# Chunk inverses kept as stacked 64x64 blocks and multiplied in 64x64 TensorE tiles, in a gated delta-rule and expert kernel

**Trace summary.** How to read it: one execution, slowest core, us unless ns; L and a number is a source line. 1 busy time by engine, 2 the same in 40 slices (tenths; PEclk the granted TensorE clock), 3 DMA queues, 4 the chain that set the end, 5 groups by cost and what they waited for, 6 DMA issues and landing times.

```text
span 491.4 us, 12428 instructions; the slowest of 8 cores (488.0 to 491.4 us)
## 1 busy us (share of the span) xinstructions
PE 401.6 (82%) x4234; PEld 328.6 (67%) x4234; DVE 412.6 (84%) x982; ACT 375.9 (76%) x935; POOL 300.6 (61%) x317
## 2 busy tenths in 40 slices
PE   0757789996789757899999999999999999997663
PEld 0635578885677545678777877777877877785541
DVE  2367889998999477999999999999999999987541
ACT  2863468788576547899899999999999989988630
POOL 2953287675650154563788988988898896474201
PEclk9986799999999789999999999999999999999965
DMA  8997327554400213302305235325432200000000
GB/s 220 308 333 239 87 87 257 181 185 153 170 2 2 59 30 107 109 14 97 66 2 151 45 108 151 55 97 153 73 110 52 51 2 2 2 2 1 2 1 23
DMA packets 11406, 46.56 MB, mean 95 GB/s; under 512 B 1320, under 2 KB 3792, under 8 KB 7248
## 3 DMA queue, kind: packets, MB, share of 16 engines
q1 hardware_dynamic: 10048, 41.05, 26.5%
q0 software_dynamic: 1296, 4.72, 5.6%
HBM read 50.19 MB, written 0.29 MB: 103 GB/s over the span
## 4 chain that ended last, share of the span: by engine, by line
issue 26%; POOL 19%; DMA 11%; DVE 4%; PE 3%; ACT 2%; POOLq 1%; DVEq 0%; ACTq 0%
DMA w_hi<-in_wattn 10%; POOL y_rms L1121 3%; POOL E_strict_beta L1072 3%; POOL identity_beta L1064 3%; POOL k_weighted L1088 2%; POOL k_weighted_hi L1089 2%; POOL M_lo L1107 1%; POOL y_unit L1127 1%; DVE conv L77 1%; POOL A_lo L1101 1%; POOL w_lo L1055 1%; DVE neg_P L1384 1%; DMA decay_rows<-decay_scratch 1%; POOL y L1115 1%; PE b_shared L1691 1%
## 5 line engine op out<-in xcount | busy, mean ns | idle before, releaser
L1215 ACT CAST X_XT<-b_X 128x512 f16<-128x512 f32 x192 | 114.4, 596 | 15.4 <-PE b_X L1602 13.0
L313 POOL TENSOR_TENSOR expert_lo<-expert_raw,expert_hi 128x512 f16<-128x512 f32 x64 | 80.5, 1269 | 44.2 <-ACT expert_hi L371 43.9
L1384 DVE TENSOR_TENSOR neg_P<-b_P,level_masks 128x256 f16<-128x256 f32 x192 | 76.1, 397 | 16.9 <-PE b_P L1589 14.4
L562 DVE TENSOR_TENSOR hidden_lo<-hidden,hidden_hi 128x256 f16<-128x256 f32 x64 | 48.3, 754 | 17.2 <-ACT hidden_hi L394 16.8
L1602 PE MATMUL b_X<-neg_P,X_XT 128*128 128x128 f16 x320 | 53.2, 220 | 8.4 <-DVE neg_P L1384 8.3
L1589 PE MATMUL b_P<-X_XT,A_hi 128*128 128x128 f16 (+1 forms) x384 | 51.3, 215 | 7.6 <-DVE neg_P L1384 3.8
L387 ACT ACTIVATE hidden<-hid_ps,b 128x256 f32<-128x256 f32 x64 | 30.4, 475 | 33.1 <-PE hid_ps L720 23.1
L1602 PE MATMUL b_X<-X_XT,neg_P 128*128 128x128 f16 x320 | 52.9, 219 | 0.0
L1115 POOL TENSOR_TENSOR y<-o_chunk,silu_z 128x256 f32<-128x256 f32 x16 | 11.6, 726 | 60.8 <-DVE o_chunk L1419 60.8
L371 ACT CAST expert_hi<-expert_raw 128x512 f16<-128x512 f32 x64 | 38.5, 610 | 12.6 <-DMA expert_raw<-in_wffn 12.6
L1055 POOL TENSOR_TENSOR w_lo<-w_raw,w_hi 128x512 f16<-128x512 f32 x36 | 41.4, 1162 | 8.5 <-DMA w_hi<-in_wattn 8.3
(11 more groups left out here) (279 smaller groups left out, 1453.6 us busy)
## 6 DMA issues: line engine op xcount, KB each, us to landing
expert_raw<-in_wffn SPq DMA_DIRECT2D x16, 1024.0 KB, 7.0
w_raw<-in_wattn SPq DMA_DIRECT2D x16, 1024.0 KB, 8.2
w_hi<-in_wattn POOLq DMA_DIRECT2D x9, 512.0 KB, 5.5
decay_rows<-decay_scratch SPq DMA_DIRECT2D x16, 256.0 KB, 5.4
w_lo<-in_x SPq DMA_DIRECT2D x1, 1792.0 KB, 21.6
level_masks<-in_nmask SPq DMA_DIRECT2D x1, 448.0 KB, 11.1
small_inputs<-in_small SPq DMA_DIRECT2D x1, 265.0 KB, 4.9
x_tok<-in_x SPq DMA_DIRECT2D x1, 256.0 KB, 3.0
```

The costliest lines, as they stand in the source:

```text
L313: g.tensor_tensor(wl[:, u % (2 * ERING), cols], raw[:, u % URING, cols], wh[:, u % (2 * ERING), cols], ALU.subtract).then_inc(s_lo, 1)
L562: v.tensor_tensor(gl[:, n % IC], g32[n % GRING][:], gh[:, n % IC], ALU.subtract).then_inc(s_gl, 1)
L1215: a.copy(XX[(k + 1) % 2][:, u], b_X[:, u]).then_inc(s_X[ch], 1)
L1384: v.tensor_tensor(nP[:, 2 * ch:2 * ch + 2, 0:width(k)], src, S["nmask"][:, k:k + 1, 0:width(k)].to_broadcast([P, 2, width(k)]), ALU.mult). ...
```

**Timings so far.**

| | before |
|---|---|
| time, three runs | 497.88, 497.63, 495.27 us; median 497.63 |
| profiled execution, span of the slowest core | 491.4 us (cores 488.0 to 491.4); the page gives no other time for it |
| busy, share of the span | VectorE 412.6 us (84%), TensorE 401.6 (82%), ScalarE 375.9 (76%), GpSimd 300.6 (61%) |
| costliest groups | copy to X_XT 114.4 us, mask to neg_P 76.1 us, level products to b_X 53.2 + 52.9 us, to b_P 51.3 us |
| chain that ended last | issue 26%, GpSimd 19%, DMA 11% |

**Reference program.**

```python
xn = layernorm(x)
qkv = xn @ W_qkv.T; conv = silu(causal_conv4(qkv))          # 16 key heads, 32 value heads, 128 wide
q, k = l2norm(...), l2norm(...)
def step(state, inp):                                       # 256 tokens, one by one
    q_t, k_t, v_t, b_t, d_t = inp
    state = state * d_t
    delta = (v_t - k_t @ state) * b_t
    state = state + outer(k_t, delta)
    return state, q_t @ state
s = (rmsnorm(o * silu(z)) * norm_w) @ W_out.T
g = silu(mixture_of_8_experts(xn))
return x + s * g
```

**Modification.** A level below the last only couples tokens inside one half of the chunk, so the two 64x64 diagonal blocks are kept one above the other: `X_XT`, `neg_P`, the masks and the bank `b_P` lose half their columns, and `b_X` becomes two banks, one for each chunk. Each 128x128 level product becomes two 64x64 ones, one for the top 64 partitions and one for the bottom 64. After the level before the last, ScalarE also copies the two diagonal blocks to `XT_final`; the last level makes only the off-diagonal block. GpSimd clears the empty corner of the three `XT_final` buffers once, and the first mask takes two operations instead of one.

```diff
@@ -608,6 +612,8 @@
                     dve.wait_ge(s_c2, 64)
                     v.tensor_copy(S["id16"][:].rearrange("p (n t) -> p n t", n=4),
                                   ident[:].unsqueeze(1).to_broadcast([P, 4, P])).then_inc(s_id, 1)
+                    for h in HALVES:
+                        v.tensor_copy(S["idhalf"][h], ident[h, h].unsqueeze(1).to_broadcast([HB, 4, HB])).then_inc(s_id, 1)
                     v.tensor_copy(S["nmask"][:], S["nmask32"][:]).then_inc(s_id, 1)
                 if head_part(n):
                     head_hi(*head_part(n))
...
@@ -853,8 +859,9 @@
         Mh = ring("M_hi", [P, 4, P], F16)
         Ml = ring("M_lo", [P, 4, P], F16)
-        XX = [sb(f"X_XT{i}", [P, 4, 2, P], F16) for i in range(2)]
-        nP = sb("neg_P", [P, 4, P], F16)
+        XX = [sb(f"X_XT{i}", [P, 4, 2, HB], F16) for i in range(2)]
+        nP = sb("neg_P", [P, 4, HB], F16)
+        idhalf = S["idhalf"]
         XF = ring("XT_final", [P, 4, P], F16)
         Rh = sb("R_hi", [P, 2, P], F16)
...
@@ -877,8 +884,8 @@
         def bank(name, shape, dt=F32):
             return c.enter_context(nc.psum_tensor(name, shape, dt))
-        b_P = bank("b_P", [P, 4, P])
-        b_X = bank("b_X", [P, 4, 2, P])
+        b_P = bank("b_P", [P, 4, HB])
+        b_X = [bank(f"b_X{i}", [P, 4, 2, HB]) for i in range(2)]
         b_s = bank("b_s", [P, 4, P])
         shared = [bank("b_shared0", [P, 512]), S["raw_ps"][1], S["raw_ps"][0], bank("b_shared3", [P, 512])]
...
@@ -1034,6 +1040,10 @@
         @block.gpsimd
         def _(pool):
             g = nc.gpsimd
+
+            for i in range(RING):
+                g.memset(XF[i][BOTTOM, :, 0:HB], 0.0).then_inc(s_XF0, 1)
+            pool.wait_ge(s_XF0, RING)
             def head_hi(x):
...
@@ -1212,10 +1222,14 @@
                 ready(act, s_Z[ch], x.j * NLEV + k)
                 u = slice(2 * ch, 2 * ch + 2)
                 if k < NLEV - 1:
-                    a.copy(XX[(k + 1) % 2][:, u], b_X[:, u]).then_inc(s_X[ch], 1)
+                    a.copy(XX[(k + 1) % 2][:, u], b_X[ch][:, 0:2]).then_inc(s_X[ch], 1)
+                    if k == NLEV - 2:
+                        spare(act, s_dd[ch], x.j, RING)
+                        for h in HALVES:
+                            ins = a.copy(XF[x.p][h, u, h], b_X[ch][h, 0:2, 1, :])
+                        ins.then_inc(s_XFd[ch], 1)
                 else:
-                    spare(act, s_dd[ch], x.j, RING)
-                    a.copy(XF[x.p][:, u], b_X[:, u, 1, :]).then_inc(s_X[ch], 1)
+                    a.copy(XF[x.p][TOP, u, BOTTOM], b_X[ch][TOP, 0:2, 0, :]).then_inc(s_X[ch], 1)
             def right_side(x, ch):
...
@@ -1374,15 +1388,19 @@
             def mask(x, k, ch):
                 n = x.j * NLEV + k
+                u = slice(2 * ch, 2 * ch + 2)
                 spare(dve, s_Z[ch], n)
                 if k == 0:
                     ready(dve, s_Ah, x.j)
-                    src = four(Ah[x.p])[:, :, ch, :]
-                else:
-                    ready(dve, s_P[ch], x.j * (NLEV - 1) + (k - 1))
-                    src = b_P[:, 2 * ch:2 * ch + 2, 0:width(k)]
-                v.tensor_tensor(nP[:, 2 * ch:2 * ch + 2, 0:width(k)], src,
-                                S["nmask"][:, k:k + 1, 0:width(k)].to_broadcast([P, 2, width(k)]), ALU.mult).then_inc(s_nP[ch], 1)
+                    for h in HALVES:
+                        ins = v.tensor_tensor(nP[h, u, :], four(Ah[x.p])[h, :, ch, h],
+                                              S["nmask"][h, 0:1, :].to_broadcast([HB, 2, HB]), ALU.mult)
+                    ins.then_inc(s_nP[ch], 1)
+                    return
+                ready(dve, s_P[ch], x.j * (NLEV - 1) + (k - 1))
+                h, n_h = (slice(0, P), P) if k < NLEV - 1 else (BOTTOM, HB)
+                v.tensor_tensor(nP[h, u, :], b_P[h, u, :], S["nmask"][h, k:k + 1, :].to_broadcast([n_h, 2, HB]),
+                                ALU.mult).then_inc(s_nP[ch], 1)
             def residual(x, ch):
...
@@ -1584,10 +1602,13 @@
                 take_level(x, P_bank_before[ch][k])
                 ready(pe, s_X[ch], x.j * NLEV + (k - 1))
-                cols = width(k)
                 for w in range(2):
-                    last = mm(b_P[:, 2 * ch + w, 0:cols], Ah[x.p][:, unit(ch, w), :], XX[k % 2][:, 2 * ch + w, 0, 0:cols],
-                              start=True, stop=True)
+                    u, mat = 2 * ch + w, Ah[x.p][:, unit(ch, w), :]
+                    if k < NLEV - 1:
+                        for h in HALVES:
+                            last = mm(b_P[h, u, :], mat[h, h], XX[k % 2][h, u, 0, :], start=True, stop=True)
+                    else:
+                        last = mm(b_P[BOTTOM, u, :], mat[TOP, BOTTOM], XX[k % 2][TOP, u, 0, :], start=True, stop=True)
                 last.then_inc(s_P[ch], 1)
             def level_X(x, k, ch):
...
@@ -1595,28 +1616,34 @@
                 ready(pe, s_nP[ch], x.j * NLEV + k)
                 if k == 0:
                     spare(pe, s_X[ch], x.j * NLEV)
-                    mm(b_X[:, 2 * ch:2 * ch + 2].rearrange("p u a t -> p (u a t)"), id16[:, 0:P], id16[:],
-                       start=True, stop=False, skip_group_check=True)
-                for u in range(2 * ch, 2 * ch + 2):
-                    side = lambda a: b_X[:, u, a, :]
-                    grow = lambda a, lhs, rhs: mm(side(a), lhs, rhs, start=False, stop=True, skip_group_check=True)
+                    mm(b_X[ch][:, 0:2].rearrange("p u a t -> p (u a t)"), id16[:, 0:P],
+                       idhalf[:].rearrange("p n t -> p (n t)"), start=True, stop=False, skip_group_check=True)
+                if k == NLEV - 1:
+
+                    ready(pe, s_XFd[ch], x.j)
+                for w in range(2):
+                    u, xx = 2 * ch + w, XX[k % 2]
+                    grow = lambda h, a, lhs, rhs: mm(b_X[ch][h, w, a, :], lhs, rhs, start=False, stop=True, skip_group_check=True)
                     if k == 0:
-                        grow(0, nP[:, u, :], id16[:, 0:P])
-                        last = grow(1, id16[:, 0:P], nP[:, u, :])
+                        for h in HALVES:
+                            grow(h, 0, nP[h, u, :], idhalf[h, 0, :])
+                        for h in HALVES:
+                            last = grow(h, 1, idhalf[h, 0, :], nP[h, u, :])
+                    elif k < NLEV - 1:
+                        for h in HALVES:
+                            grow(h, 0, xx[h, u, 1, :], nP[h, u, :])
+                        for h in HALVES:
+                            last = grow(h, 1, nP[h, u, :], xx[h, u, 1, :])
                     else:
-                        xt = XX[k % 2][:, u, 1, :]
-                        if k < NLEV - 1:
-                            grow(0, xt, nP[:, u, :])
-                            last = grow(1, nP[:, u, :], xt)
-                        else:
-                            cols = width(k)
-                            last = mm(b_X[0:cols, u, 1, :], nP[:, u, 0:cols], xt, start=False, stop=True, skip_group_check=True)
+                        last = mm(b_X[ch][TOP, w, 0, :], nP[BOTTOM, u, :], xx[BOTTOM, u, 1, :], start=True, stop=True)
                 last.then_inc(s_Z[ch], 1)
             def solve(x, ch):
                 ready(pe, s_Rh[ch], x.j)
                 ready(pe, s_X[ch], x.j * NLEV + (NLEV - 1))
+                if x.j == 0:
+                    pe.wait_ge(s_XF0, RING)
                 if ch == 0:
                     spare(pe, s_Dl[1], x.j)
                 else:
...
@@ -1759,8 +1786,9 @@
             "acca": sb("attn_sum", [P, NT, H]),
             "ident": sb("identity", [P, P]),
             "id16": sb("identity4_16", [P, 4 * P], F16),
-            "nmask32": sb("level_masks32", [P, NLEV, P]),
-            "nmask": sb("level_masks", [P, NLEV, P], F16),
+            "nmask32": sb("level_masks32", [P, NLEV, HB]),
+            "nmask": sb("level_masks", [P, NLEV, HB], F16),
+            "idhalf": sb("identity_halves_16", [P, 4, HB], F16),
             "cw": sb("conv_w", [P, NHK * 16]),
             "nw": sb("norm_w", [P, 1]),
             "b1": sb("b1", [P, NE * IC]),
...
@@ -1800,8 +1828,11 @@
         b = t >> k
         masks[:, k, :] = -((b[:, None] % 2 == 1) & (b[None, :] == b[:, None] - 1)).astype(np.float32)
     masks[:, 0, :] = masks[:, 0, :].T
+    top = t < HB
+    folded = np.where(top[:, None, None], masks[:, :, :HB], masks[:, :, HB:])
+    folded[:, NLEV - 1, :] = -(~top[:, None]).astype(np.float32)
     rank = np.tile(np.arange(NE, 0, -1, dtype=np.float32), (P, 1))
-    return ident, masks, rank
+    return ident, np.ascontiguousarray(folded), rank
 def kernel(L0_attn_x, L0_attn_W_qkv, L0_attn_W_z, L0_attn_W_b, L0_attn_W_a, L0_attn_conv_w, L0_attn_dt_bias,
...
```

More of the change, by code:

```diff
@@ L22 @@
 NLEV = 7
+HB = P // 2
 FW = KH * 768
@@ L40 @@
 CORES = 8
+HALVES = (slice(0, HB), slice(HB, P))
+TOP, BOTTOM = HALVES
 Step = namedtuple("Step", "j p")
@@ L898, in attention_phase @@
```

(4 more changed lines are left out.)

**Effect.** The kernel now needs 9.6% more time.

The changed kernel is 9.6% slower: four runs gave 566.33, 568.36, 544.44 and 543.28 us, and the ratio to the kernel before is 1.0959 (95% interval 1.0912 to 1.1006). Repeated on another chip it took 544.64 us against 496.86, ratio 1.0967 (1.0928 to 1.1005). In the first two of the four runs the cores of one die or of both had a lower granted clock; such runs enter no ratio and no time given as measured in this document, and as the profiled run was one of them, the lines of after come from the repetition (profiled execution 544.77 us, span 542.7 us).

What follows compares the result with a forecast made beforehand. It took three nearly full compute engines, none bounding alone. TensorE's 1.0 to 1.5 us more per head against up to 1.0 us from the shorter chain nets about +0.3 us over 16 heads, +5 us: 503 us, range 480 to 530.

Steps and rivals of the forecast that it cites:

- the price of changing TensorE's tile: TensorE, level products: entering and leaving the smaller tile costs about 0.21 us, twelve times more per head, 2.5 us.
- the relief of the other engines: Smaller copies and masks: per head ScalarE gains at least 0.9 us and VectorE 1.3 us, of 17.7 us.
- the ten middle masks: VectorE, per head: each mask goes from 419 to about 287 ns, 1.3 us saved.
- waits would hide a part: TensorE's mask waits, about 0.5 us per head for the identity product and as much elsewhere, can hide part of the additions.
- A pair of tile products as dear as one full product: TensorE, level products: a pair of 64-column products is taken to cost what one of 128 columns does.
- the other side that the prediction named: Top and bottom tiles run at once, level products shrink 1.5 us per head, relief comes through: about 483 us; faster 0.40.
- Copies: ScalarE, twelve X_XT copies per head: from 597 to 390 ns each, 2.5 us saved.
- the new diagonal copies: ScalarE, four more copies per head: at most 0.39 us each, 1.6 us added.
- the shorter chain: Chain of mask, product, copy shortens at every level: up to 1.0 us won per head.

**Why the prediction was wrong.**

The prediction was 503 us, slightly slower: it added the price of changing TensorE's tile and took off the relief of the other engines. The direction was right; the size was not, 544 us. The main cause, the first mask, was not in the sum, and the relief in it hardly came.

- **The main cause: the first mask in two operations.** The sum priced only the ten middle masks of a head and put the change of the first one at nothing, without a reason. It is the one mask whose inputs both lie in SBUF, and the stacked layout makes two half-height operations of it. In the second chunk each of the two ended just behind a GpSimd instruction: they took 0.62 and 0.99 us, ending 0.07 and 0.08 us after GpSimd's own, where the single one had taken 0.69 us. TensorE therefore stood idle 1.58 us per head instead of 0.57, and its granted clock fell to half (1.2 GHz) during or soon after each such wait, which it had never done in the steady heads before. That split alone, put into the kernel before, made it 7.25% slower (529.70 against 493.96 us); taken out of the changed kernel, it brought the ratio to the kernel before from 1.0967 down to 1.0384. The Trainium skill, "SBUF — State Buffer", section "SBUF: two separate sides", has a rule for this: a VectorE operation with two SBUF inputs and a GpSimd instruction that reads SBUF exclude each other for a whole instruction. By that rule an operation more can mean one wait more whatever its width. The trace agrees for the two GpSimd instructions of the second chunk, but not for the small one (4 elements per partition) of the first: beside it the two halves took 0.22 us each, without a wait. No run moved the GpSimd instructions, so that they are what the mask waits for is read from the times alone.
- **The clock was no term at all.** A large part of the loss from the split is not the wait itself: filling it with eight products of no use brought the clock back to 1.00 in all windows of 18 us from 264 to 444 us and won 4.0 of the 9.7 points, 20 of some 48 us. That is 1.2 us per head, of 2.9.
- **The change of tile: right in kind and in price.** The prediction took 0.21 us for leaving and entering the full-size tile, twelve times more per head, 2.5 us, of which waits would hide a part and leave 1.0 to 1.5 us. In a timeline a group of six pairs of tile products had 0.095 us ahead of it beyond the usual pitch and took 0.31 us to the next full-size product, 0.13 us more than six pairs at 0.03 us: about 0.22 us together. The Trainium skill, "TensorEngine Tiling (Array Packing)", section "Key Properties", says that changing the tiling mode drains the engine; the 0.095 us ahead of the group fit that, and no run shows the draining itself. In time, going from tiles to products of 64 columns on the whole array, with the first mask whole, brought the ratio from 1.0384 to 0.9936: 4.5 points, 22 us or 1.4 us per head.
- **A pair of tile products as dear as one full product: wrong, on the safe side.** Pairs started some 0.03 us apart, against 0.055 us for one product of 128 columns. By these figures (an estimate) a group of level products costs TensorE 0.41 us in tiles, where six products of 128 columns at that pitch make 0.33: with some fourteen groups, about 1 us per head more than before, and not 2.5. The products did speed up, and this was the other side that the prediction named, 483 us, but the changes of tile ate it.
- **The relief: mis-sized.** Copies took 374 ns (390 assumed), masks 286 ns (287), the new diagonal copies 259 ns each (0.39 us allowed). But ScalarE's idle time ahead of the copies rose from 10.3 to 35.9 us, because TensorE came late. With split and tiles both undone, the kernel was 0.64% faster than before (493.69 against 496.86 us), and its whole-array products of 64 columns have a part in that: 3 us in all, 0.2 us per head, where the prediction counted on up to 1.0 us from the shorter chain. That kernel's clock also fell to half four times between 264 and 444 us, against never before; no run shows what it would win without that.

So even the kernel that the sum had priced, with the first mask whole, came out at 513.26 us, 19 us slower than before and not 5: 1.2 us per head, 1.4 for the tiles less 0.2 of relief.

In points of the time before: the split 5.8, the tiles 4.5, the layout -0.6, together 9.7. The shares depend on the order in which they are undone: with the products put on the whole array first, the tiles account for 3.3 and the split for 7.0. Either way the split is the larger.

**What to carry to other kernels.**

When a layout change turns one VectorE operation with two SBUF inputs into two, count the waits behind GpSimd, not the elements: here half the elements cost 1.6 us instead of 0.7. Look at what stands idle meanwhile; a TensorE that is nearly full can lose its clock around one longer gap per round, and here the lost clock cost 1.2 us per head, where the gap had grown by 1.0 us. And before products are moved into smaller tiles, try one product on the whole array with half the columns: a group took 0.19 us instead of 0.31. In the runs here such products mixed the two halves and gave wrong inverses; a right kernel would need the stationary operand to be zero outside the diagonal blocks, and what that costs no run shows.

**What the runs showed of the hardware that was not expected.**

Adding work made the kernel faster: eight idle products per head, 544 to 523 us, with the granted clock back at 1.00. With one wait of 1.58 us in a round of 20.7 us the clock fell to half in every one of nine rounds; in the kernel before with only the mask split, a wait of 1.97 us per round went with a fall in five rounds of eight. The top and bottom tile products took about 0.03 us a pair, as much as a single 64-column product on the whole array and less than a 128-column one at 0.055 us, so the two tiles do run at once. And a VectorE operation of half the partitions was not cheaper than the whole one beside GpSimd's larger instructions: 0.62 and 0.99 us in the second chunk, where the whole one took 0.69.
